# Vision transformer block on one core: who rounds, who sums weights and who applies the first layer norm in the embedding

### Which function is being tuned?

```python
xn = _rms_norm(patches)                                   # 16 x 36 x 768
# _act_quant: clip(round(x * 127 / max|x| of the row), -128, 127) / scale
# _weight_quant: clip(round(w / mean|w|), -1, 1) * mean|w|
proj = jnp.einsum('bnd,od->bno', act_quant(xn), weight_quant(weight))   # D = 256
h = jnp.concatenate([cls, proj], axis=1) + pos_embedding
h = h + _L0_attn_ref(_layernorm(h, axis=-1), Wqkv, Wout, bout)
h = h + _L0_ffn_ref(_layernorm(h, axis=-1), w_q, w_k, w_gate, value_experts, output_experts)
```

### What was edited?

Six steps of the embedding are placed anew. The rounded fp32 values, offset included, are transposed as they are (with the fp32 identity, into two PSUM banks of each pair 0-1 and 6-7), and VectorE takes the offset off while it moves them from PSUM to SBUF as bf16; ScalarE's copy and VectorE's bf16 pass ahead of the transposes are gone, with the bf16 identity. The sum of the weights' magnitudes moves from VectorE to ScalarE. The first layer norm is applied by ScalarE as `h * rstd + nmr`, for which GpSimd works out `nmr = -mean * rstd`, a new instruction per group. The bias rows and the total go to other PSUM banks, and the order on the engines is adapted.

```diff
+        QTB = (0, 6)
-                 ("turn", 4), ("embed", 2), ("turn", 5), ("x", 0), ("embed", 3), ("x", 1), ("embed", 4), ("x", 2),
+                 ("turn", 4), ("embed", 2), ("turn", 5), ("embed", 3), ("x", 0), ("x", 1), ("embed", 4), ("x", 2),
...
-            rstd_of(0, 0)
-            rstd_of(0, 1)
+            def shift_of(g):
+
+                pool.wait_ge(sm["rstd_ready"], g + 1)
+                pool.tensor_scalar(nmr[:, g:g + 1], mv[:, 0, g, 0:1], rstd[:, 0, g:g + 1], -1.0,
+                                   ALU.mult, ALU.mult).then_inc(sm["nmr_ready"], 1)
+
+            for g in range(2):
+                rstd_of(0, g)
+                shift_of(g)
             for g in range(G - 1):
-                pool.wait_ge(sm["xhat_ready"], g + 1 if g + 2 < G else G)
+                pool.wait_ge(sm["nmr_ready"], g + 1 if g + 2 < G else G)
                 qkv_lo(g)
                 if g + 2 < G:
                     rstd_of(0, g + 2)
+                    shift_of(g + 2)
...
-            def quantised_T(g):
-
-                act.wait_ge(sm["qT_ps"], g + 1)
-                if g >= NQT:
-                    act.wait_ge(sm["proj_ps"], g - NQT + 1)
-                src = ps[:, g % 2, :].bitcast(BF16)[:, 0:DC * (R + 1)].rearrange("p (c t) -> p c t", c=DC)
-                act.activation(qT[:, g % NQT, :, 0:R], src[:, :, 0:R], ACT.Copy).then_inc(sm["qT2_sb"], 1)
+            def absolute_weights():
+
+                act.wait_ge(tokw_in, 16)
+                act.activation(absjunk[:], tw[:], ACT.Abs, accum_out=small[:, 0:1]).then_inc(sm["wabs"], 1)
+
+            def x1_hat(g):
+
+                act.wait_ge(sm["nmr_ready"], g + 1)
+                if g >= 2:
+                    act.wait_ge(sm["x1T_ps"], g - 1)
+                act.activation(xhat[:, g % 2], h[:, g], ACT.Identity, bias=nmr[:, g:g + 1],
+                               scale=rstd[:, 0, g:g + 1]).then_inc(sm["xhat_ready"], 1)
...
-            for g in range(2, G):
-                x1_hi(g)
-                w2_hi(g - 2)
+            for g in range(3, G):
+                x1_hat(g)
+                x1_hi(g - 1)
+                w2_hi(g - 3)
+            x1_hi(G - 1)
+            w2_hi(3)
...
-            def quantised(g):
-
-                dve.wait_ge(sm["yround_ready"], g + 1)
-                if g >= NQB:
-                    dve.wait_ge(sm["qT_ps"], g - NQB + 1)
-                dve.tensor_scalar(qb[:, g % NQB], xp[0:R, g], ROUND, 127.0, ALU.subtract,
-                                  ALU.min).then_inc(sm["qb_ready"], 1)
+            def quantised_T(g):
+
+                dve.wait_ge(sm["qT_ps"], g + 1)
+                if g >= NQT:
+                    dve.wait_ge(sm["proj_ps"], g - NQT + 1)
+                o = QTB[g % 2]
+                dve.tensor_scalar(qT[:, g % NQT, :, 0:R].rearrange("p (a c) t -> p a c t", a=2),
+                                  ps[:, o:o + 2, 0:DC // 2 * R].rearrange("p a (c t) -> p a c t", t=R),
+                                  ROUND, 127.0, ALU.subtract, ALU.min).then_inc(sm["qT_sb"], 1)
...
-            dve.tensor_reduce(small[:, 0:1], tw[:], AX, ALU.add, apply_absolute_value=True).then_inc(sm["wabs"], 1)
-            quantised(1)
...
+            quantised_T(1)
             absmax(3)
             quant_scales([3])
-            quantised(2)
...
             absmax(4)
+            quantised_T(2)
             absmax(5)
             quant_scales([4, 5])
...
-            quantised(3)
+            quantised_T(3)
             embed(0)
-            quantised(4)
+            quantised_T(4)
             embed(1)
-            quantised(5)
-            ln_apply(0, 0)
+            quantised_T(5)
             embed(2)
-            ln_apply(0, 1)
+            embed(3)
             x1_lo(0)
-            embed(3)
-            ln_apply(0, 2)
+            embed(4)
             x1_lo(1)
...
-                dst = ps[:, g % 2, :].bitcast(BF16)
                 for c in range(DC):
-                    ins = pe.transpose(dst[:, c * (R + 1):c * (R + 1) + R], qb[:, g % NQB, c * P:(c + 1) * P],
-                                       ident_bf[0:R, 0:R])
+                    o = c % (DC // 2) * R
+                    ins = pe.transpose(ps[:, QTB[g % 2] + c // (DC // 2), o:o + R], xp[0:R, g, c * P:(c + 1) * P],
+                                       cst[0:R, 0:R])
```

More of the change, by code:

```diff
@@ L118, in vit_block @@
         cst = sbuf(ctx, "cst", [P, NCONST])
-        ident_bf = sbuf(ctx, "ident_bf", [P, P], BF16)
         gate_sel = sbuf(ctx, "gate_sel", [NH2 * NE, NH2, DH2], F32R)
@@ L151, in vit_block @@
         sqjunk = sbuf(tok, "sqjunk", [R, 2, DIN])
-        NQB = 3
-        qb = sbuf(tok, "qb", [R, NQB, DIN], BF16)
+        absjunk = sbuf(tok, "absjunk", [P, DC * D], BF16)
         NQT = 4
@@ L168, in vit_block @@
         dqs = sbuf(tok, "dqs", [R, G])
+        nmr = sbuf(tok, "nmr", [R, G])
         tok.close()
@@ L244, in vit_block @@
         out_done = sem("out_done")
-        names = """pool_setup ident_ready bias_ps bias_sb wabs tot_ps wscale clip_t tern_pre tern_ready sq_done msq_ready rrms_ready
-            qpar dqs_ready amaxed yround_ready qb_ready qT_ps proj_ps h0_ready lnv_ready rstd_ready xhat_ready x1T_ps x1hi_ready
-            x1lo_ready x1_twice wqhi_ready wqlo_ready w2hi_ready w2lo_ready act_read rope_t proj1_ps qT2_sb
+        names = """pool_setup bias_ps bias_sb wabs tot_ps wscale clip_t tern_pre tern_ready sq_done msq_ready rrms_ready
+            qpar dqs_ready amaxed yround_ready qT_ps proj_ps h0_ready lnv_ready rstd_ready nmr_ready xhat_ready x1T_ps x1hi_ready
+            x1lo_ready x1_twice wqhi_ready wqlo_ready w2hi_ready w2lo_ready act_read rope_t proj1_ps qT_sb
             s_ps exp_ready en_ready pv_ps den_ps rden_ready yT_ready yT_pad op_ps h0b_ready h1_ready x2T_ps x2hi_ready
@@ L566, in proj_read @@
                     if n == 0:
-                        act.wait_ge(sm["qb_ready"], G)
+                        act.wait_ge(sm["qT_ps"], G)
                     im = slice(a * B // 2, (a + 1) * B // 2)
@@ L587, in bias_rows @@
                 act.wait_ge(sm["bias_ps"], 1)
-                act.activation(biasb[:], ps[0:R, 7, :].rearrange("p (a d) -> p a d", a=2),
+                act.activation(biasb[:], ps[0:R, 4, :].rearrange("p (a d) -> p a d", a=2),
                                ACT.Copy).then_inc(sm["bias_sb"], 1)
@@ L593, in _ @@
             square(1)
-            quantised_T(0)
             round_up(1)
+            absolute_weights()
             square(2)
             square(3)
-            quantised_T(1)
-            square(4)
+            bias_rows()
             act.wait_ge(sm["tern_pre"], 1)
@@ L602, in _ @@
             round_up(2)
+            square(4)
+            round_up(3)
             square(5)
-            bias_rows()
-            quantised_T(2)
-            round_up(3)
             round_up(4)
-            quantised_T(3)
             round_up(5)
             wq_hi(0)
-            quantised_T(4)
             wq_hi(1)
-            quantised_T(5)
+            x1_hat(0)
+            wq_hi(2)
+            x1_hat(1)
             x1_hi(0)
-            wq_hi(2)
             wq_hi(3)
+            x1_hat(2)
             x1_hi(1)
             wq_hi(4)
-            for g in range(2, G):
-                x1_hi(g)
-                w2_hi(g - 2)
+            for g in range(3, G):
[4 more added lines that the diff above has]
+            w2_hi(3)
             def x1_pairs(hf):
@@ L834, in _ @@
             absmax(0)
-            dve.wait_ge(ident_in, 16)
-            dve.tensor_copy(ident_bf[:], cols("ident")).then_inc(sm["ident_ready"], 1)
             quant_scales([0])
             absmax(1)
-            quantised(0)
             quant_scales([1])
-            dve.wait_ge(tokw_in, 16)
-            dve.tensor_reduce(small[:, 0:1], tw[:], AX, ALU.add, apply_absolute_value=True).then_inc(sm["wabs"], 1)
-            quantised(1)
+            quantised_T(0)
             dve.wait_ge(sm["tot_ps"], 1)
-            step("wscale", dve.tensor_scalar(small[:, 1:2], ps[:, 6, 0:1], 1.0 / (D * DIN), Q_EPS, ALU.mult, ALU.max))
+            step("wscale", dve.tensor_scalar(small[:, 1:2], ps[:, 5, 0:1], 1.0 / (D * DIN), Q_EPS, ALU.mult, ALU.max))
             step("wscale", dve.reciprocal(small[:, 2:3], small[:, 1:2]))
@@ L858, in _ @@
             dve.tensor_scalar(dqs[:], amc[:], small[0:R, 3:4], None, ALU.mult).then_inc(sm["dqs_ready"], 1)
-            quantised(3)
+            quantised_T(3)
             embed(0)
-            quantised(4)
+            quantised_T(4)
             embed(1)
-            quantised(5)
-            ln_apply(0, 0)
+            quantised_T(5)
             embed(2)
-            ln_apply(0, 1)
+            embed(3)
             x1_lo(0)
-            embed(3)
-            ln_apply(0, 2)
+            embed(4)
             x1_lo(1)
-            embed(4)
-            ln_apply(0, 3)
+            embed(5)
             x1_lo(2)
-            embed(5)
-            ln_apply(0, 4)
             x1_lo(3)
```

(21 more changed lines are left out.)

### Where does the old version spend its time?

The page is one execution under the profiler, slowest core; times in us unless marked ns, Lnnn a source line. Parts: engine busy times, 40 slices in busy tenths (PEclk is TensorE's granted clock), DMA queues, the critical chain, the costliest instruction groups (busy, mean ns, idle before and its releaser), DMA issues.

```text
span 245.7 us, 5124 instructions
## 1 busy us (share of the span) xinstructions
PE 216.1 (88%) x2053; PEld 190.1 (77%) x2053; DVE 175.3 (71%) x321; ACT 102.5 (42%) x202; POOL 75.1 (31%) x79
## 2 busy tenths in 40 slices
PE   0146789999877989999999999999999999999993
PEld 0125679999765669997778887877989999999993
DVE  2779978763899777933445565666599979979972
ACT  3777849946663127675341161454301112020000
POOL 1133787000262242300505548655843000000000
PEclk9999979999999999999999999999999999999999
DMA  7997000000000010000612006119105254432102
GB/s 207 264 347 304 1 3 1 0 3 0 5 3 3 3 65 25 0 0 0 196 76 85 3 1 213 46 47 256 69 0 174 67 182 156 159 105 51 50 0 100
DMA packets 7181, 20.08 MB, mean 82 GB/s; under 512 B 1043, under 2 KB 1878, under 8 KB 6902
## 3 DMA queue, kind: packets, MB, share of 16 engines
q1 hardware_dynamic: 7158, 19.76, 25.0%
HBM read 19.07 MB, written 0.68 MB: 80 GB/s over the span
## 4 chain that ended last, share of the span: by engine, by line
PE 61%; DVE 27%; issue 6%; ACT 2%; DMA 1%; POOL 1%; DVEq 0%; POOLq 0%
PE ps L263 16%; PE ps L265 15%; PE ps L264 15%; DVE gx L1095 7%; PE ps L1407 3%; DVE rden L927 2%; PE ps L1437 2%; DVE oelo L1069 2%; DVE en L910 2%; PE ps L1234 2%; PE ps L1277 2%; DVE amax L774 1%; DMA xp<-x_rows 1%; DVE stat L803 1%; PE ps L1291 1%
## 5 line engine op out<-in xcount | busy, mean ns | idle before, releaser
L1033 DVE COPY_PREDICATED v<-onehot,ps 128x512 f32<-128x512 uint8 (+3 forms) x40 | 26.1, 660 | 24.2 <-PE ps L265 24.1
L1095 DVE TENSOR_TENSOR gx<-maskb,oT 128x1184 fp32r<-128x1184 bf16 x31 | 42.3, 1412 | 0.6 <-PE ps L265 0.6
L263 PE MATMUL ps<-gx,oelo 128*128 128x296 f32 x124 | 37.8, 305 | 0.6 <-DVE gx L1095 0.6
L265 PE MATMUL ps<-gx,oehi 128*128 128x296 f32 x124 | 37.2, 300 | 0.0
L264 PE MATMUL ps<-gx,oehi 128*128 128x296 f32 x124 | 36.9, 298 | 0.0
L263 PE MATMUL ps<-vehi,x2lo 128*128 128x512 f32 (+3 forms) x90 | 35.1, 390 | 0.0
L264 PE MATMUL ps<-velo,x2hi 128*128 128x512 f32 (+3 forms) x90 | 33.3, 370 | 0.0
L265 PE MATMUL ps<-vehi,x2hi 128*128 128x512 f32 (+3 forms) x90 | 33.1, 368 | 0.0
L470 POOL TENSOR_TENSOR velo<-veraw,vehi 128x1024 fp32r<-128x1024 f32 x8 | 19.1, 2390 | 23.4 <-ACT vehi L657 18.4
L263 PEld LDWEIGHTS ps<-gx,oelo 128*128 128x128 f32 x124 | 23.3, 188 | 1.8 <-issue 1.3
L264 PEld LDWEIGHTS ps<-gx,oehi 128*128 128x128 f32 x124 | 23.4, 189 | 0.0
(11 more groups left out here) (161 smaller groups left out, 521.8 us busy)
## 6 DMA issues: line engine op xcount, KB each, us to landing
maskb<-mask_rows SPq DMA_DIRECT2D x32, 148.0 KB, 3.7
veraw<-value_w SPq DMA_DIRECT2D x8, 512.0 KB, 3.8
oeraw<-output_w SPq DMA_DIRECT2D x8, 512.0 KB, 3.7
xp<-x_rows SPq DMA_DIRECT2D x6, 336.0 KB, 8.2
wqraw<-w_qkv SPq DMA_DIRECT2D x1, 1280.0 KB, 12.7
w2raw<-w_qkgate SPq DMA_DIRECT2D x1, 1088.0 KB, 14.9
tw<-tok_weight SPq DMA_DIRECT2D x1, 768.0 KB, 6.8
out<-yo SPq DMA_DIRECT2D x4, 148.0 KB, 1.9
```

The source lines that it names most:

```text
L263: pe.matmul(o, llo, rhi, start=start, stop=False)
L265: return pe.matmul(o, lhi, rhi, start=False, stop=stop)
L1033: dve.copy_predicated(v2[0:m, t, h0:h1], bcast(onehot[0:m, t, h0:h1, e], 2, DH2), ps[0:m, JBANK[n], 0:(h1 - h0) * DH2].rearrange("p (a b) ...
L1095: dve.tensor_tensor(gx[:, k % NGR].rearrange("p a b t -> p a (b t)"), bcast(maskb[:, w % NMR, k % MEU], 1, 2), oT[:, c % 2].bitcast(F32), ...
```

### How fast was the old version?

| | before |
|---|---|
| time, median of 3 runs (lowest to highest) | 247.32 us (246.5 to 248.21) |
| span of the profiled execution | 245.7 us |
| busy: TensorE, VectorE, ScalarE, GpSimd | 216.1, 175.3, 102.5, 75.1 us |
| chain that ended last: TensorE, VectorE, issue, ScalarE, GpSimd | 61%, 27%, 6%, 2%, 1% |

### Faster or slower?

Slower: a run takes 0.86% more time than it did.

The changed kernel took 249.03 us (median of 6 runs, 248.4 to 250.35), the kernel before, beside it on the same chip, 247.15 us (6 runs, 246.5 to 248.21). The ratio is 1.0086, 95% interval 1.0062 to 1.0109: about 2 us slower.

What follows compares the result with a forecast made beforehand. TensorE's last layer-normed transposes were taken as the bound; statistics 0.9 us later plus 1.4 us of longer GpSimd rounds, less about 1 us slack, left +1.2 us: 248.5 us, range 246.2 to 250.4 us.

Steps and rivals of the forecast that it cites:

- What bounds the stretch: TensorE: the last layer-normed group's transposes, from 36.23 us, end what the change touches; delaying them delays the end.
- VectorE about 2 us less busy in all: VectorE: loses the weight sum, six roundings and six layer norms, gains six moves out of PSUM; about 2 us less.
- The price of a move: VectorE's move out of PSUM: estimated 0.8 us for 666 values, from 0.46 us for a pass over 296 values.
- The weight sum's 0.2 us of gain: VectorE loses the 1.75 us weight sum, but it sat ahead of a wait and ScalarE needs nearly as long.
- The second group's statistics 0.9 us later: VectorE: four moves replace three roundings between the ternary weight and these statistics, making them about 0.9 us later.
- GpSimd's rounds from 1.95 to 2.3 us: GpSimd: the new product, 0.19 us plus hand-overs, lengthens each round; four rounds to the last group cost 1.4 us more.
- The slack of 1 us: TensorE: the last transposes waited behind a projection, so about 1 us of the last layer norm's 2.3 us delay is absorbed.
- the forecast's +1.2 us: Whole kernel: the net loss left from the last layer norm's 2.3 us delay after about 1 us of slack.
- The clock as a risk of 1 to 2 us more: TensorE: gaps could leave it at its lower clock for some more projections, costing 1 to 2 us.
- The way to the other side: Strongest counter-case: the move takes only 0.55 us, GpSimd's product hides, VectorE's relief is kept, and the time is 246.0 us.

### Why was the prediction right, and where its steps were off?

The main cause: VectorE's six passes that move the transposed values out of PSUM. They take 0.85 us each where the passes they replace took 0.55 us, four of them stand between the ternary weight and the second group's layer-norm statistics where three of the old passes stood, and these statistics came at 27.43 instead of 26.00 us. With nothing but these six moves put back on ScalarE the kernel took 247.28 us against 246.56 us for the kernel before beside it, 0.2% more, where the whole change cost 0.86% (249.03 against 247.15 us), so that three fifths of the loss by the medians and three quarters by the ratios are gone; the fp32 transposes, the weight sum on ScalarE and the new layer norm were all still in that kernel. The change of the embedding alone, without anything of the layer norm, cost at least as much as the whole (249.44 us against 246.87 us).

The forecast, 248.5 us with 246.2 to 250.4 us and most of the chance on a change within 1%, held the measured 249.03 us. Its steps:

- What bounds the stretch: right. The last layer norm's transposes on TensorE came 2.32 us later (38.55 against 36.23 us) and the profiled span grew by 2.8 us. The rest came from the lower clock that this execution had until 41 us, and from there the projections ran without a gap.
- VectorE about 2 us less busy in all: right (175.3 to 173.4 us).
- The price of a move, 0.8 us by scaling a PSUM pass of 296 values: right (0.85 us, 0.77 us to the next instruction), though scaled by the width alone the 0.46 us would have given 1.03 us; the fixed part that this takes off was not priced. The Trainium skill, "VectorE: DVE Perf Modes", section "Why PSUM operands drop a tier", says that a one-source pass over fp32 loses its double rate when it reads PSUM; the trace agrees: above a one-value instruction's 0.15 us, 768 values from SBUF cost (0.55 - 0.15) / 768 = 0.52 ns each, 666 values from PSUM (0.85 - 0.15) / 666 = 1.05 ns each.
- The weight sum's 0.2 us of gain: too large; the step behind it started at 13.12 against 13.18 us. ScalarE's sum ended later than VectorE's had, at 12.38 against 11.54 us, but before, the total had then waited on TensorE behind a group's transposes, so both kernels reached it at about 12.5 us. (ScalarE of the changed kernel, then TensorE of the kernel before.)

```profile
...
12.19 0.19 ACT L547 ACTIVATION_READ_ACCUMULATOR absjunk<-tw 128x1 f32 x1
...
```

```profile
...
12.06 0.74 PE L1131 MATMUL ps<-ident_bf,qb 111*128 111x111 bf16 x6 [3.17 <-DVE qb L799]
12.59 0.55 PE L1118 MATMUL ps<-small,ones 128*128 128x1 f32 x2
...
```

- The second group's statistics 0.9 us later: the direction right, the size too small, measured 1.43 us. Four moves of 0.77 us for three passes of 0.47 us, each to the next instruction, add 1.67 us, and a wait of 0.37 us for TensorE fell away; the 0.2 us of gain ahead of them didn't come, and VectorE waited another 0.25 us for the last group's sum of squares. That sum was late because ScalarE copies the bias rows ahead of the ternary weight now, and their constants landed late: the chain of waits of the changed kernel goes through that DMA. With the constants there in time, in the execution with spare matmuls, the statistics came at 27.19 us, 1.19 us late. (Columns of the chain: start, length, what.)

```profile
...
3.52 10.69 DMA cst<-constants
...
14.25 2.06 PE ps L1117 x4
...
16.33 0.60 ACT biasb L601
...
```

- GpSimd's rounds from 1.95 to 2.3 us: the mechanism right, the size too large. They went from 1.90 to 2.10 us. The product does add 0.35 us (without it a round took 1.75 us), but the power itself fell from 0.67 to 0.55 us, since VectorE no longer applied the layer norm beside it, and the forecast had left that out. Four rounds cost 0.8 us more, not 1.4 us. It is luck that the two errors cancelled: last layer norm 2.3 us later in the forecast, 2.34 us in the profile.
- The slack of 1 us, taken off because the last transposes waited behind a projection: this is the step that failed, and why the forecast's +1.2 us fell short of the measured +1.9 us; without it the sum would have been +2.3 us, as the profiles have it at the transposes. In the profile before, the transposes stood 1.13 us behind the last layer norm's end because the two projections ahead of them ran at the lower clock (granted 0.81 and 0.85 from 30 to 40 us). With spare matmuls, whose results nothing reads, in TensorE's gaps the granted clock was 1.00, and the same kernel had its transposes 0.30 us behind the layer norm's end. So most of the slack came with the clock of that execution. In the changed kernel no slack was used, as the projections ahead hang on the same chain: the layer norm was 2.34 us late and the transposes 2.32 us, since the first projection itself came later too (35.02 against 32.70 us).
- The clock as a risk of 1 to 2 us more: it may be behind part of the spread of single executions (248.4 to 250.35 us, and 248.58 to 249.13 us with the clock held) but is not the main cause. With spare matmuls and the granted clock at 1.00 through the stretch the changed kernel still took 248.69 us against 246.87 us for the kernel before, and against 247.55 us for the kernel before with spare matmuls too; in the profiles of these two with spare matmuls the first value projection lies 2.03 us apart (43.08 against 41.05 us). Why their medians lie only 1.1 us apart stays open.
- The way to the other side, a move of 0.55 us and a hidden product, 246.0 us: it didn't come. The product alone is not settled either. Without it (nothing in its place but a column of zeros, so that the first layer norm doesn't take the mean off) the rounds were 1.75 us, but the kernel took 249.45 us, and 248.56 us with spare matmuls that held the clock (248.69 us with the product).

The layer norm's part adds something of its own, and the two parts' costs do not add up to the whole. Moved alone, it cost 0.6% (248.16 against 246.87 us); with the clock held in all, the first value projection came 1.14 us later than before with the layer norm alone, 1.20 us with the embedding alone and 2.03 us with both. With the moves back on ScalarE the second statistics were 0.85 us earlier than in the kernel before while the last layer norm started no earlier (34.76 against 34.68 us): four rounds 0.2 us longer and the product of 0.27 us ahead of them used the lead up. By these profiles, then, the layer norm's cost is hidden as long as VectorE's relief is not spent on the moves.

Open: why the embedding alone costs somewhat more in the median (249.44 us, and 249.78 us with spare matmuls) than together with the layer norm's move; its only profile with held clock was of the fastest execution. Nor is it shown why the kernel with the moves back on ScalarE ran in two groups of five, 246.49 to 247.06 and 247.51 to 247.68 us; the landing of the constants, behind which VectorE of that kernel waited 0.91 us in its profile, may be the reason.

### What carries over to other kernels?

Before a pass is moved from one engine to another, price it where its operand will lie and count only what stands ahead of the step that later rounds are chained to: here VectorE's total fell by 1.9 us and the kernel still lost, since the added time stood ahead of the second group's statistics and the saved time behind them or beside a wait. Slack read from one profile is worth its length only if every execution has it; look whether it comes from a lower granted clock, and whether the step that makes it hangs on the chain that the change delays. When one engine alternates a critical small step with a large one, a further small step lengthens every round.

### What did the runs show of the hardware?

GpSimd's one-value power took 0.55 us alone, 0.81 us when it began beside VectorE's SBUF-to-SBUF rounding pass, 0.65 to 0.67 us beside its layer-norm pass (33.98 us in the kernel before, the pass from 33.83 us), and 2.00 us in the changed kernel beside the two passes over the weight (13.56 to 15.56 us; the passes run from 13.51 to 15.53 us). Beside VectorE's moves out of PSUM it took 0.55 us. From the kernel before:

```profile
...
23.87 0.56 DVE L799 TENSOR_SCALAR qb<-xp 111x768 bf16<-111x768 f32 x1
...
33.83 0.41 DVE L814 TENSOR_SCALAR xhat<-h,mv,rstd 111x256 f32<-111x256 f32 x1
...
```

```profile
...
24.02 0.81 POOL L447 TENSOR_TENSOR rstd<-lnv,half_neg 111x1 f32<-111x1 f32 x1 [3.59 <-DVE lnv L805]
...
```

From the changed kernel:

```profile
...
27.52 0.85 DVE L814 TENSOR_SCALAR qT<-ps 128x666 bf16<-128x666 f32 x1
...
```

```profile
...
27.67 0.55 POOL L447 TENSOR_TENSOR rstd<-lnv,half_neg 111x1 f32<-111x1 f32 x1 [1.12 <-DVE lnv L821]
...
```

So the moves out of PSUM made the first two groups' powers shorter, and the layer norm's move to ScalarE those in the rounds, which is why the rounds grew less than forecast: with the layer norm alone moved the powers in the rounds took 0.55 to 0.56 us, with the embedding alone changed 0.65 to 0.68 us. The Trainium skill, "SBUF — State Buffer", section "Who interferes with whom", says that VectorE in a two-port mode and GpSimd contend for SBUF ports that they share, and that whichever of them issues first holds these for its whole instruction while the other waits; the trace agrees by these durations.

Spare matmuls kept the granted clock at 1.00 in the stretch and took the changed kernel from a spread of 1.95 to 0.55 us (six and four executions), but in the kernel before they gained nothing: 247.55 against 246.97 us, with single executions up to 249.69 us.
